# Routed experts: the rests of three experts in one block of four 32-column tiles, and the last sure block closed ahead of the branch

**Profiler page.** How to read it: one execution, slowest core, us unless ns; L and a number is a source line. 1 busy time by engine, 2 the same in 40 slices (tenths; PEclk the granted TensorE clock), 3 DMA queues, 4 the chain that set the end, 5 groups by cost and what they waited for, 6 DMA issues and landing times.

```text
span 499.9 us, 9173 instructions
## 1 busy us (share of the span) xinstructions
PE 457.1 (91%) x2645; PEld 257.0 (51%) x2646; DVE 330.6 (66%) x947; ACT 260.3 (52%) x490; POOL 149.4 (30%) x200
## 2 busy tenths in 40 slices
PE   7529897999999999999989999999999999999970
PEld 3215443554455445554445666666666666666630
DVE  3899999999999999669845555555555433333320
ACT  5898887279528852345445555554545333333320
POOL 3010100021002200400243554554555444444431
PEclk9769999999999999999999999999999999999995
DMA  7822500255024402355397787777777445445441
GB/s 271 273 78 86 185 5 1 84 131 146 1 85 107 64 0 87 104 76 150 104 203 233 188 231 188 172 185 189 177 179 179 83 80 84 82 80 87 83 80 23
DMA packets 39006, 60.55 MB, mean 121 GB/s; under 512 B 8233, under 2 KB 18729, under 8 KB 38962
## 3 DMA queue, kind: packets, MB, share of 16 engines
q0 software_dynamic: 10384, 23.38, 27.2%
q1 hardware_dynamic: 26514, 36.61, 22.8%
q10 hardware_dynamic: 2064, 0.02, 0.2%
HBM read 37.68 MB, written 22.30 MB: 120 GB/s over the span
## 4 chain that ended last, share of the span: by engine, by line
PE 72%; DVE 14%; DMA 5%; ACT 3%; issue 2%; SPq 1%; POOL 0%; DVEq 0%; POOLq 0%; ACTq 0%
PE bank L1067 6%; PE bank L1068 6%; PE bank L1069 6%; PE bank L1266 4%; PE bank L1262 4%; PE bank L1263 4%; PE bank L1238 4%; PE bank L1240 4%; PE bank L1242 4%; PE bank L1241 4%; PE bank L1239 4%; PE bank L1243 4%; PE bank L1079 3%; PE bank L1081 3%; PE bank L1082 3%; PE bank L1207 3%
## 5 line engine op out<-in xcount | busy, mean ns | idle before, releaser
L569 POOL DMA_INDIRECT out_dram<-xb,sidx x35 | 55.9, 1597 | 82.2 <-ACT xb L910 69.8
L1067 PE MATMUL bank<-xT,W 128*128 128x512 f16 x176 | 66.7, 379 | 1.1 <-DVE sgt L1630 1.1
L1069 PE MATMUL bank<-xT,W 128*128 128x512 f16 x176 | 66.7, 379 | 0.0
L1068 PE MATMUL bank<-xT,W 128*128 128x512 f16 x176 | 66.7, 379 | 0.0
L1765 DVE TENSOR_TENSOR hS<-bank,hS 128x384 f16<-128x384 f32 x35 | 19.4, 555 | 67.5 <-ACT hS L902 67.5
L910 ACT ACTIVATE xb<-bank,wcol 128x512 f32<-128x512 f32 x35 | 24.1, 688 | 54.3 <-PE bank L1266 54.3
L896 ACT ACTIVATE sgt<-bank 128x352 f32<-128x352 f32 x35 | 16.2, 463 | 68.0 <-PE bank L1243 67.8
L1238 PE MATMUL bank<-W,xT 128*128 x136 | 42.5, 313 | 1.2 <-DVE W L1334 1.0
L1239 PE MATMUL bank<-W,xT 128*128 x136 | 42.5, 313 | 0.0
L1243 PE MATMUL bank<-W,xT 128*128 x136 | 42.5, 313 | 0.0
L1241 PE MATMUL bank<-W,xT 128*128 x136 | 42.5, 313 | 0.0
(11 more groups left out here) (274 smaller groups left out, 1028.8 us busy)
## 6 DMA issues: line engine op xcount, KB each, us to landing
out_dram<-W POOLq DMA_DIRECT2D x12, 256.0 KB, 5.3
stage<-L_ffn_down_w_in SPq DMA_DIRECT2D x12, 256.0 KB, 3.6
sim<-L_ffn_down_w_in SPq DMA_DIRECT2D x12, 256.0 KB, 3.9
stage<-L_ffn_gate_w_in SPq DMA_DIRECT2D x16, 176.0 KB, 3.4
stage<-L_ffn_up_w_in SPq DMA_DIRECT2D x16, 176.0 KB, 4.4
sim<-L_ffn_gate_w_in SPq DMA_DIRECT2D x16, 176.0 KB, 3.5
sim<-L_ffn_up_w_in SPq DMA_DIRECT2D x16, 176.0 KB, 4.6
W<-x_in SPq DMA_DIRECT2D x2, 1024.0 KB, 6.8
```

The lines of the kernel that those rows point to most:

```text
L569: pool.indirect_dma_start(out=out, out_offset=bass.IndirectOffsetOnAxis(ap=sidx[:, p:p + 1], axis=0), in_=y2[:, p, :], in_offset=None, com ...
L1067: pe.matmul(o, wh, xT[:, 0, c, :], start=(c == 0), stop=False)
L1068: pe.matmul(o, wh, xT[:, 1, c, :], start=False, stop=False)
L1069: last = pe.matmul(o, wl, xT[:, 0, c, :], start=False, stop=(c == KD - 1))
```

**Timings so far.**

| what | value |
|---|---|
| time, three executions | 503.37 us median (500.93 to 504.22) |
| the profiled execution | 501.75 us, span 499.9 us |
| TensorE busy | 457.1 us (91%) |
| VectorE busy | 330.6 us (66%) |
| ScalarE busy | 260.3 us (52%) |
| GpSimd busy | 149.4 us (30%) |
| chain of waits that ended last | TensorE 72%, VectorE 14%, DMA 5% |

**Computes.**

```python
x = x + attention_mix(ctx_512, layernorm(x))          # sparse attention map, added to x
# then, on 2048 rows of 512, with 8 experts (I = 352), 2 of them per row, and a shared expert:
logits = x @ router_w.T
probs = softmax(logits)
topk_w, topk_idx = top_k(probs, 2)
topk_w = topk_w / sum(topk_w)
combine[row, topk_idx] += topk_w
for e in range(8):
    moe_out += combine[:, e] * ((silu(x @ gate_w[e]) * (x @ up_w[e])) @ down_w[e])
shared = (silu(x @ s_gate_w + s_gate_b) * (x @ s_up_w + s_up_b)) @ s_down_w + s_down_b
x = x + moe_out + shared
```

**Patch.** Block 22 becomes a mixed block. A block count is now the count over 128, rounded to nearest, and the experts are sorted by it, then by what is over. Of the three experts that rank last, the last puts up to 64 rows over its full blocks into the mixed block, the two others up to 32 each; who has more than fits (or has a last block over half full) keeps a padded block. All blocks behind 22 move by one label. The mixed block multiplies by column tiles of 32: each group of 32 rows is stationary for its own expert's weights and writes its own 32 partitions. A row may stand in it twice, so a 128x128 matrix that is 1 where two slots hold the same row sums them before the scatter, and the second copy's index is sent to a dummy row. Head blocks are 25 instead of 21; the loop runs 3 times instead of 6. Blocks 31 and 32 leave the loop, 32 in the form for the last block, and it is closed before the number of used blocks is read.

```diff
+MIXED = 22
+MIX_LABEL = BLOCKS
+HEAD_BLOCKS = MIXED + 3
+SLOTS = ((E - 1, 0, 32), (E - 1, 32, 64), (E - 2, 64, 96), (E - 3, 96, 128))
+FIRST_USE = [0, 4, 7, 11, 14, 18, 21, MIXED]
...
-BLOCK_AT = [2, 2, 2, 3, 3] + [2] * (HEAD_BLOCKS - 5)
+BLOCK_AT = [2, 2, 2, 3, 3] + [2] * (MIXED - 6) + [0] * 4
...
-            pool.iota(k128, [[P, 16]], base=0, channel_multiplier=0, allow_small_or_imprecise_dtypes=True).then_inc(s_const, 1)
+            pool.iota(k128, [[P, 16]], base=P // 2, channel_multiplier=0, allow_small_or_imprecise_dtypes=True).then_inc(s_const, 1)
...
+            pool.iota(label[:, 0:MIXED], [[1, MIXED]], base=0, channel_multiplier=0, allow_small_or_imprecise_dtypes=True)
+            pool.memset(label[:, MIXED:MIXED + 1], float(MIX_LABEL))
+            link(pool.iota(label[:, MIXED + 1:BCOLS], [[1, BCOLS - MIXED - 1]], base=MIXED, channel_multiplier=0,
+                           allow_small_or_imprecise_dtypes=True))
+            pool.tensor_copy(label16, label).then_inc(s_const, 1)
...
+            if isinstance(j, int) and j == MIXED:
+                pool.wait_ge(s_midx, 1)
+                link2(pool.tensor_copy(sidx[:, p:p + 1], midx[:, :]), s_si, j + 1)
+            else:
+                link2(pool.tensor_copy(sidx[:, p:p + 1], idx[:, bass.ds(j, 1)]), s_si, j + 1)
...
+        def mixed_parts():
+
+            act.wait_ge(s_y2ps, MIXED + 1)
+            act.wait_ge(d_y[0], 16 * NB)
+            act.activation(ylast[:, 0, :], bank[2 + MIXED % 2][:, :], ACT.Copy, scale=wcol[:, MIXED:MIXED + 1]).then_inc(s_parts, 1)
+
+        def mixed_y():
+
+            act.wait_ge(s_merged, 1)
+            act.wait_ge(d_sc[MIXED % 2], 16 * (MIXED // 2))
+            act.activation(y2[:, MIXED % 2, :], bank[2 + MIXED % 2][:, :], ACT.Copy).then_inc(s_y2, 1)
...
+            if isinstance(j, int) and j == MIXED + 2:
+                mixed_y()
...
+            elif isinstance(j, int) and j == MIXED + 1:
+                mixed_parts()
...
+        def mixed_up(j, p):
+
+            pe.wait_ge(s_x2, j + 1)
+            pe.wait_ge(s_h2, j - 1)
+            for c in range(KD):
+                for s, part in ((0, GU_HI), (0, GU_LO), (1, GU_HI)):
+                    for o, half in ((bank[4 + 2 * p], 0), (bank[5 + 2 * p], I)):
+                        for r, n0, n1 in SLOTS:
+                            w = r * EW + part + c * GU + half
+                            last = pe.matmul(o[n0:n1, 0:I], xT2[:, p, s, c, n0:n1], W[:, w:w + I],
+                                             start=(c == 0 and s == 0 and part == GU_HI), stop=(c == KD - 1 and s == 1))
+            last.then_inc(s_gu2, 1)
+
+        def mixed_down(j, p):
+            pe.wait_ge(s_h2hi, j + 1)
+            pe.wait_ge(s_y2, j - 1)
+            for s, part in ((0, DN_HI), (0, DN_LO), (1, DN_HI)):
+                if s:
+                    pe.wait_ge(s_h2lo, j + 1)
+                for c in range(DC):
+                    for r, n0, n1 in SLOTS:
+                        w = r * EW + part + c * D
+                        last = pe.matmul(bank[2 + p][n0:n1, :], hT2[:, s, c, p, n0:n1], W[:, w:w + D],
+                                         start=(c == 0 and s == 0 and part == DN_HI), stop=(c == DC - 1 and s == 1))
+            last.then_inc(s_y2ps, 1)
+
+        def mixed_merge():
+
+            pe.wait_ge(s_midx, 1)
+            pe.wait_ge(s_parts, 1)
+            pe.matmul(bank[2 + MIXED % 2][:, :], merge, ylast[:, 0, :], start=True, stop=True).then_inc(s_merged, 1)
+
+        def slot_columns():
+
+            pe.wait_ge(s_slot_row, 1)
+            pe.transpose(bank[1][:, 0:P], slot_row.to_broadcast([P, P]), ident[:, :]).then_inc(s_slot_cols, 1)
...
+            if isinstance(j, int) and j == MIXED:
+                pe.wait_ge(s_wloD, lows_done(len(UNITS)))
+                mixed_up(j, p)
+                routed_down(j - 1, 1 - p, where(j - 1))
+                return
...
-            elif j % 4 == 0 and j < HEAD_BLOCKS:
-                pe.wait_ge(s_wloD, lows_done(SECOND + j // 4 * PER_EXPERT))
+            elif j in FIRST_USE:
+                pe.wait_ge(s_wloD, lows_done(SECOND + FIRST_USE.index(j) * PER_EXPERT))
...
-            routed_up(j, p, at)
+            routed_up(j, p, at, mixed_merge if isinstance(j, int) and j == MIXED + 2 else None)
             if first_block:
                 down_part(NB - 1, TB - 1, range(3, SC), True)
+            elif not alone and isinstance(j, int) and j - 1 == MIXED:
+                mixed_down(j - 1, 1 - p)
...
+        slot_columns()
         routed_x(0, 0, 0)
...
-            keep_warm(2 if j >= SURE else 4)
+            keep_warm(2)
...
-        link(dve.scalar_tensor_tensor(key, nblk, float(E), io8, ALU.mult, ALU.subtract))
+        dve.scalar_tensor_tensor(key, nblk, 1024.0, io8, ALU.mult, ALU.subtract)
+        link(dve.scalar_tensor_tensor(gap, nblk, float(-P), cnt, ALU.mult, ALU.add))
+        link(dve.tensor_scalar(over_, gap, 0.0, None, ALU.max))
+        link(dve.scalar_tensor_tensor(key, over_, float(-E), key, ALU.mult, ALU.add))
         link(dve.max(sorted_key, key))
         dve.max_index(order.bitcast(U32), sorted_key, key).then_inc(s_order, 1)
-        link(dve.tensor_tensor(above_, key.rearrange("p (o f) -> p o f", o=1).to_broadcast([P, E, E]),
-                               key.rearrange("p (e o) -> p e o", o=1).to_broadcast([P, E, E]), ALU.is_gt))
-        link(dve.tensor_tensor(above_, above_, nblk.rearrange("p (o f) -> p o f", o=1).to_broadcast([P, E, E]), ALU.mult))
+        dve.tensor_scalar(c6, key, sorted_key[:, E - 2:E - 1], None, ALU.is_le)
+        link(dve.tensor_scalar(c5, key, sorted_key[:, E - 3:E - 2], None, ALU.is_le))
+        dve.tensor_tensor(above_, key.rearrange("p (o f) -> p o f", o=1).to_broadcast([P, E, E]),
+                          key.rearrange("p (e o) -> p e o", o=1).to_broadcast([P, E, E]), ALU.is_gt)
+        link(dve.scalar_tensor_tensor(cap, key, sorted_key[:, E - 1:E], c5, ALU.is_le, ALU.add))
+        dve.scalar_tensor_tensor(where_o, c5, 5.0, c6, ALU.mult, ALU.subtract)
+        link(dve.scalar_tensor_tensor(nfull, cap, 32.0, over_, ALU.mult, ALU.is_lt))
+        link(dve.tensor_tensor(nfull, nblk, nfull, ALU.add))
+        dve.scalar_tensor_tensor(where_o, cap, -2.0, where_o, ALU.mult, ALU.add)
+        dve.tensor_scalar(nslots, nfull, float(P), None, ALU.mult)
+        link(dve.tensor_tensor(above_, above_, nfull.rearrange("p (o f) -> p o f", o=1).to_broadcast([P, E, E]), ALU.mult))
+        dve.scalar_tensor_tensor(mix_at, where_o, 32.0, nslots, ALU.mult, ALU.subtract)
         link(dve.tensor_reduce(first, above_, AX.X, ALU.add))
-        dve.tensor_tensor(ends, first, nblk, ALU.add)
-
-        link(dve.scalar_tensor_tensor(slotr, first.rearrange("p (o e) -> p o e", o=1).to_broadcast([P, NT, E]), float(P),
-                                      bank[2][:, 0:NT * E].rearrange("p (g e) -> p g e", g=NT), ALU.mult, ALU.add))
+        dve.tensor_tensor(inside, bank[2][:, 0:NT * E].rearrange("p (g e) -> p g e", g=NT),
+                          nslots.rearrange("p (o e) -> p o e", o=1).to_broadcast([P, NT, E]), ALU.is_lt)
+        dve.scalar_tensor_tensor(in_mix, mix_at.rearrange("p (o e) -> p o e", o=1).to_broadcast([P, NT, E]), float(P * MIX_LABEL),
+                                 bank[2][:, 0:NT * E].rearrange("p (g e) -> p g e", g=NT), ALU.add, ALU.add)
+        link(dve.scalar_tensor_tensor(shift, first, float(P), mix_at, ALU.mult, ALU.subtract))
+        dve.tensor_tensor(ends, first, nfull, ALU.add)
+
+        link(dve.scalar_tensor_tensor(slotr, shift.rearrange("p (o e) -> p o e", o=1).to_broadcast([P, NT, E]), float(P * MIX_LABEL),
+                                      inside, ALU.subtract, ALU.mult))
+        link(dve.tensor_tensor(slotr, slotr, in_mix, ALU.add))
...
-            link(dve.tensor_tensor(eqh[:, at, :], each(iota16, BCOLS), over(hig16, BCOLS), ALU.is_equal))
+            link(dve.tensor_tensor(eqh[:, at, :], each(label16, BCOLS), over(hig16, BCOLS), ALU.is_equal))
...
-        dve.tensor_copy(used_i[:, :], used_f)
+        dve.tensor_scalar(used_i[:, :], used_f, 1.0, None, ALU.add)
...
+            dve.tensor_tensor(slot_row, rown[:, MIXED:MIXED + 1], zer[:, MIXED:MIXED + 1], ALU.add).then_inc(s_slot_row, 1)
...
+            if isinstance(j, int) and j == MIXED // 2:
+                merged_rows()
...
+        def merge_slots():
+
+            dve.wait_ge(s_slot_cols, 1)
+            dve.wait_ge(s_slot_row, 1)
+            link(dve.tensor_scalar(merge, bank[1][:, 0:P], slot_row, None, ALU.is_equal))
+
+        def merged_rows():
+
+            dve.tensor_tensor(dummy_off, dumf, slot_row, ALU.subtract)
+            link(dve.tensor_tensor(merge_later, merge, upper, ALU.mult))
+            link(dve.tensor_reduce(later, merge_later, AX.X, ALU.add))
+            link(dve.scalar_tensor_tensor(later, later, 0.0, dummy_off, ALU.is_gt, ALU.mult))
+            link(dve.tensor_tensor(later, later, slot_row, ALU.add))
```

(61 more changed lines are left out.)

**Estimate beforehand.** TensorE was taken to bound the kernel while the routed blocks run. 503.4 - 12.6 (two blocks) + 2.3 (routing) + 3 (narrow matmuls) + 1.5 (merging) = 497.6 us, range 492 to 509.

**After the run.** Faster: a run takes 2.6% less time than it did.

The changed kernel took 489.87 us (489.49 to 490.19, 6 runs) where the kernel before took 503.32 us (500.93 to 504.22, 6 runs): 0.9738 of it, interval 0.9718 to 0.9759. In a later batch on one chip it took 490.79 us beside 501.61 us, 0.9786 (0.9757 to 0.9814). The kernel before varies from batch to batch more than the changed one (its medians are 501.3 to 503.3 us), so the gain is 11 to 13 us. The forecast was 497.6 us, with 492 as the low end.

A forecast was written before the change was run, and what follows sets the result against it.

The forecast's parts named there:

- the main term: Routed blocks: if three experts' rests fit, 33 blocks are left, the branch isn't taken, and 2 x 6.29 = 12.6 us fall away.
- what the mixing adds: Additions in slot arithmetic, mixed block and end of the kernel: 2.3, 3 and 1.5 us, 6.8 us in all.
- the routing: Slot arithmetic: about fifteen small vector operations, 3 us together, of which about 2.3 us should reach the end.
- the narrow matmuls: Mixed block: 96 up and 36 down matmuls instead of 24 and 9, taken as nearly concurrent, 3 us.
- merging: Merging float32 product, extra transpose and the branch at the very end: 1.5 us together.
- the tail merely moves: After the last block: closing, then scatters that wait for one another, keep their shape and only move; no added time.
- The upper bound: Mixed block: wholly serial tiles would cost 16.5 us, giving about 511 us; no separate chance stated.
- The rival of which I was most afraid: Rests don't fit: blocks 33 and 34 run after closed block 32, bubble some 4 us, 514 us; one in five.

**Why the prediction was wrong.**

The direction and the main term were right. The step that failed is what the mixing adds: the forecast put 6.8 us (2.3 for the routing, 3 for the narrow matmuls, 1.5 for merging), and the trace shows 2.4. The largest mis-sized term is the narrow matmuls, 0.4 us where 3 were put. So the time, 489.87 us, fell below the stated range of 492 to 509.

- The main cause of the outcome: two of 35 routed blocks fall away, because three experts' rests share one block. Each is a step of 6.29 us in which TensorE never idles, 12.6 us together. With the number of blocks capped at 33, block 32 closed ahead of the branch and no mixing, the kernel took 489.25 us where the one before took 501.45.
- That the tail merely moves was right for a reason that I had not seen. The forecast treated the close ahead of the branch as a detail. It is what makes the 12.6 us real, so this part of the forecast was lucky. With only the two blocks taken away the kernel took 495.25 us: a branch that is not taken jumps over three nested pairs of blocks, TensorE then stands idle for 4.03 and again 2.42 us, waiting for nothing that the trace shows, its granted clock averages 0.62 over the next 9 us, and half of the gain is lost. With the close ahead, all of TensorE's work stands before the jump and only the last scatter is still in flight. The changed kernel with the old tail took 496.78 us. With one pair of blocks in the branch and the old tail, the kernel of 33 blocks took 488.45 us, and the pause was gone without the close ahead. Whether length or nesting of the skipped code makes the pause, and by what mechanism, stays open. In the kernel before none of this showed, since its branch was taken.
- The term for the tiles was the one that failed most. I put 3 us for 132 narrow matmuls instead of 33, between bounds of 0 and 16.5. By turns the four tiles overlap nearly wholly: 96 matmuls take 3.7 us and 36 take 2.1, and each of the two steps grows by 0.2 us (6.50 against 6.29), 0.4 together. The upper bound was no phantom: with all matmuls of one tile issued before those of the next, the kernel took 502.57 us.
- The routing was put at 2.3 us of 3: about 0.2 us for each of fifteen operations, and one idle piece of VectorE of 0.37 us to soak some of it up. In the trace of the kernel before there are four such pieces in the stage, one ahead of each hidden tile of the shared expert (0.30, 0.30, 0.17 and 0.37 us), and they add up. The slot arithmetic itself grew by 2.7 us (3.60 to 6.26). Thirteen small operations of 2.6 us added to the kernel before cost 1.05 us, and the changed kernel's first routed block starts 0.7 us later by the clock of the trace, 1.1 us counted from the start of the stage.
- The product that merges double rows, with its transpose and the branch at the end, was put at 1.5 us. The merging step grows by 0.9 us; the branch at the end costs nothing that the trace shows (from the landing that releases the last scatter to the end of its instruction it is 2.42 us, 2.40 in the kernel before).
- The sum with measured terms: 12.6 less, 1.1 + 0.4 + 0.9 more, so 10.2 us. In the batch in which the kernel before took 501.61 us that gives 491.4 us, and 490.79 were measured. Two pairs of kernels, each in one batch, price the mixing as a whole: the changed kernel with the old tail took 1.5 us more than 33 blocks without mixing and with the old tail (496.78 against 495.25), and the changed kernel 2.3 us more than 33 blocks without mixing and with one pair in the branch (490.79 against 488.45). In the first comparison the terms explain 4.4 us of the miss of 7.7: the kernel before took 503.32 us there, near the 503.4 that the forecast started from, so the sum gives 493.1 us and 489.87 were measured. The other 3.3 us no run explains. The kernel before spread over 3.3 us in its six executions there and took 501.3 to 501.6 us in the later batches, so most of them may lie in its median; part of the miss is then luck of the base and not of the forecast.
- The rival of which I was most afraid, that the rests don't fit, had one chance in five and didn't happen. Its price of 514 us was too low, though: when forced, by letting no rest into the mixed block, the kernel took 522.95 us. Two pairs of blocks run behind the close, each with a bubble of 3.6 us, and 37 blocks run instead of 35, so 12.6 us come on top that the forecast left out.

**What to carry to other kernels.**

Small groups of rows with different weights can share one pass if each takes a column tile of its own and the tiles are issued by turns; here the pass then cost nearly what one full product costs (3.7 against 3.58 us). Count what is removed in steps of the engine that never idles, and ask where the removed branch now jumps: the path that was taken before hides what the other one costs. Before moving work off an engine that something waits for, look whether it frees a buffer that a load is waiting for: both moves of VectorE's work tried here delayed a weight load, by 3.3 and by 0.6 us, and the kernels took 7 to 8 and 1.4 us more than the changed one.

**What the runs showed of the hardware that I had not expected.**

- A branch not taken over three nested pairs of routed blocks stopped TensorE for 4.03 and 2.42 us with nothing to wait for that the trace shows; over one pair it showed no pause. It cost about 7 us of the kernel's time (495.25 against 488.45, in two batches whose kernels before took 501.45 and 501.61), and the clock fell from 1.00 to an average of 0.62.
- 96 matmuls of 128x32 by 352 columns take 3.7 us with the four tiles by turns and 12.75 us tile by tile, with the same operands. The 24 full matmuls of a common block take 3.58 us.
- Short waits can come with a lower clock. In one execution of the kernel in which the arithmetic of the weight bases was moved back, TensorE waited 0.87 and 0.97 us within 2 us. The clock then averaged 0.96 over 260 to 300 us, and the first routed block took 1.7 us longer from its first up matmul to its hidden tile (5.96 against 4.29 in the changed kernel). That execution was the slowest of five, and in the kernel before waits of 0.36 and 1.00 us at the same place left the clock at 1.00, so what tips it isn't shown.
